# A fused attention and FFN kernel: the prologue's clears, x work, modulation and loads are placed anew

**Profiler page.** The page is one execution under the profiler, slowest core; times in us unless marked ns, Lnnn a source line. Parts: engine busy times, 40 slices in busy tenths (PEclk is TensorE's granted clock), DMA queues, the critical chain, the costliest instruction groups (busy, mean ns, idle before and its releaser), DMA issues.

```text
span 555.1 us, 13734 instructions
## 1 busy us (share of the span) xinstructions
PE 506.8 (91%) x4259; PEld 393.6 (71%) x4259; DVE 432.0 (78%) x1211; ACT 311.4 (56%) x639; POOL 211.2 (38%) x333
## 2 busy tenths in 40 slices
PE   2589999999999999999799899899999999999993
PEld 1357766676766667665466688788788888888893
DVE  7668788888888888888783558879697978787855
ACT  1213577778777777786555354545454554554441
POOL 7741654333334444332320151606152434334221
PEclk9979999999999999999887999999999999999997
DMA  7732033333333222224002000102010100000000
GB/s 227 245 82 77 13 89 91 89 90 88 82 84 87 75 73 72 72 72 114 12 3 59 0 1 2 48 2 48 1 47 0 43 4 23 24 4 25 1 21 19
DMA packets 33654, 30.66 MB, mean 55 GB/s; under 512 B 3223, under 2 KB 32452, under 8 KB 33492
## 3 DMA queue, kind: packets, MB, share of 16 engines
q1 hardware_dynamic: 33620, 30.23, 19.8%
HBM read 10.78 MB, written 2.14 MB: 23 GB/s over the span
## 4 chain that ended last, share of the span: by engine, by line
PE 61%; DVE 26%; issue 5%; ACT 3%; POOL 2%; DMA 1%; DVEq 0%; SPq 0%; ACTq 0%; POOLq 0%
PE smax L850 15%; PE pv L760 11%; PE st L1018 6%; PE smax L1043 4%; PE mx L899 3%; DVE v_blocks L1358 3%; PE pv L799 2%; DVE gen_t L1380 2%; DVE st L1192 2%; PE pv L810 2%; DVE gen_abs L1380 2%; PE st L856 2%; PE my L907 2%; ACT v_blocks L694 2%; DVE row_max L1283 2%
## 5 line engine op out<-in xcount | busy, mean ns | idle before, releaser
L1283 DVE TENSOR_REDUCE row_max<-smax 128x2 f32<-128x512 f32 x256 | 165.3, 684 | 28.8 <-PE smax L850 28.2
L630 ACT ACTIVATE prob<-st 128x512 f32<-128x512 f32 x256 | 140.8, 589 | 60.0 <-PE st L856 59.3
L703 ACT ACTIVATE prob<-smax,vec_cols 128x512 f32<-128x512 f32 x128 | 86.2, 684 | 101.4 <-PE smax L1043 101.4
L1043 PE MATMUL smax<-stacks 128*128 128x512 f32 x384 | 119.8, 420 | 1.3 <-DVE rot_all L1343 1.3
L1018 PEld LDWEIGHTS st<-ew_rot,prob 128*128 128x128 f32 x768 | 99.3, 191 | 21.4 <-ACT prob L703 9.0
L1018 PE MATMUL st<-ew_rot,prob 128*128 128x128 f32 x768 | 102.4, 276 | 8.4 <-ACT prob L703 8.4
L850 PE MATMUL smax<-stacks 60*128 60x256 f32 x512 | 104.6, 316 | 5.3 <-DVE row_max L1283 4.6
L850 PEld LDWEIGHTS smax<-stacks 60*128 60x128 f32 x512 | 72.8, 189 | 46.8 <-DVE row_max L1283 24.5
L856 PE MATMUL st<-stacks 62*128 62x256 f32 x512 | 104.9, 318 | 0.2 <-ACT prob L630 0.2
L1358 DVE SCALAR_TENSOR_TENSOR v_blocks<-st,w_gate,v_blocks 128x128 f32<-128x128 f32 x192 | 53.8, 342 | 28.7 <-PE st L1018 28.5
L856 PEld LDWEIGHTS st<-stacks 62*128 62x128 f32 x512 | 72.6, 189 | 2.8 <-ACT prob L630 1.4
(11 more groups left out here) (217 smaller groups left out, 774.5 us busy)
## 6 DMA issues: line engine op xcount, KB each, us to landing
stacks<-qk_parts SPq DMA_DIRECT2D x128, 128.0 KB, 2.4
w_ffn<-in_w_ffn SPq DMA_DIRECT2D x1, 2051.0 KB, 16.6
gate_b<-mod_dram SPq DMA_DIRECT2D x16, 128.0 KB, 3.0
mod_b<-mod_dram SPq DMA_DIRECT2D x16, 128.0 KB, 3.0
out<-prob SPq DMA_DIRECT2D x8, 256.0 KB, 2.3
stacks<-max_rows SPq DMA_DIRECT2D x64, 8.0 KB
mod_b<-mod_dram SPq DMA_DIRECT2D x16, 64.0 KB, 3.2
w_attn<-in_w_attn SPq DMA_DIRECT2D x1, 768.0 KB, 5.2
```

What stands on the lines that cost most here:

```text
L630: act.activation(prob[:, n % 8, :], st_bank[n % 2][:], ACT.Exp, scale=SCALE).then_inc(exp_done, 1)
L703: act.activation(hid[:, c % 4, :], smax_bank[c % 2][:], ACT.Gelu, bias=b1c[:, c:c + 1]).then_inc(gelu_ok, 1)
L1043: last = pe.matmul(smax_bank[c % 2][:], w1_parts[:, wi, P * c:P * (c + 1)], xn_parts[:, p, xi, :], start=i == 0, stop=i == 2)
L1283: dve.tensor_reduce(row_max[:, (u + 1) % 2, place(n, u + 1)[2], :], smax_bank[n % 2][:].rearrange("p (t k) -> p t k", t=TPB), AX_X, ALU.ma ...
```

**Timings so far.**

| quantity | value |
|---|---|
| time, median of 3 runs | 561.58 us (553.83 to 562.37) |
| profiled execution, its own time | 556.8 us |
| span of the profiled execution | 555.1 us |
| TensorE matmul busy | 506.8 us (91%) |
| VectorE busy | 432.0 us (78%) |
| ScalarE busy | 311.4 us (56%) |
| GpSimd busy | 211.2 us (38%) |

**Reference program.**

```python
mod = (_silu(L0_c) @ L0_wmod).reshape(16, 6, 1, -1)
sa, ca, ga, sb, cb, gb = (mod[:, i] for i in range(6))   # ga, gb: magnitude at least 0.25
h = _layernorm(x) * (1 + ca) + sa
x = x + ga * attention(h)          # softmax over 256 keys, 16 heads
h = _layernorm(x) * (1 + cb) + sb
x = x + gb * ffn(h)
# ffn: layernorm, a dense MLP (128-512-128), 6 experts (128-256-128, top 2 of 6),
# the experts' sum times expm(gens[0]) ... expm(gens[3]), and a sigmoid gate between the two
```

**Change tried.** The clears of `v_blocks`, of `q_stack` 1 and 2 and of `k_stack` 2 go to ScalarE, as activations of a broadcast one with a scale. `k_stack` 1 is cleared by VectorE in step -3, and GpSimd's clears for stack 3 move from step -3 to step -2. The normalised x of batches 0 to 2 is made by VectorE in one operation a tile (it was two GpSimd operations a batch). TensorE makes the two modulation columns that `h_t` needs first; the modulation rows are made between steps -2 and -1, in other banks. In step -1 batch 2's transposes and projections stand ahead of all scores. The FFN weights come in two loads, in steps -2 (second half) and 0 (first half), and x of batches 4 to 15 in step -1, each behind that step's stack transfers.

```diff
@@ SyncE
-            sp.dma_start(x_keep[:, 8:TILES, :], a["x"][8:TILES]...).then_inc(x_in[2], 16)
-            sp.dma_start(w_ffn[:], a["w_ffn"]).then_inc(w_ffn_in, 16)
-            sp.dma_start(eb2[:], a["eb2"]).then_inc(eb2_in, 16)
-            sp.wait_ge(mod_rows_steps, 7)
-            sp.dma_start(mod_dram, mod_rows[:]).then_inc(mod_rows_stored, 16)
...
             def step(b, f, u):
+                if f == -1:
+                    sp.wait_ge(mod_rows_steps, 7)
+                    sp.dma_start(mod_dram, mod_rows[:]).then_inc(mod_rows_stored, 16)
...
                     stack_dma((u + 3) % BUFS)
+                if f == -2:
+                    sp.dma_start(w_ffn[:, CHUNKS * P:], a["w_ffn"][:, CHUNKS * P:]).then_inc(w_ffn_in, 16)
+                    sp.dma_start(eb2[:], a["eb2"]).then_inc(eb2_in, 16)
+                if f == -1:
+                    sp.dma_start(x_keep[:, 8:TILES, :], a["x"][8:TILES]...).then_inc(x_in[2], 16)
+                if f == 0:
+                    sp.dma_start(w1, a["w_ffn"][:, 0:CHUNKS * P]).then_inc(w1_in, 16)
@@ GpSimd
-                    pool.tensor_tensor(xhat[:], x_keep[...], mv[:, :, 0:1]..., ALU.subtract).then_inc(xsub_ok, 1)
-                    pool.wait_ge(xsub_ok, b4 + 1)
-                    pool.tensor_tensor(xhat[:], xhat[:], rstd[:]..., ALU.mult).then_inc(xhat_ok, 1)
-                if f == -4:
-                    pool.memset(q_stack[:, 1].bitcast(F32), 0.0).then_inc(stack_init[1], 1)
-                    pool.memset(v_blocks[:], 0.0).then_inc(v_blocks_clear, 1)
...
-                    pool.memset(q_stack[:, 2].bitcast(F32), 0.0).then_inc(stack_init[2], 1)
+                    if f > -2:
+                        pool.tensor_tensor(xhat[:], x_keep[...], mv[:, :, 0:1]..., ALU.subtract).then_inc(xsub_ok, 1)
+                        pool.wait_ge(xsub_ok, b4 - 2)
+                        pool.tensor_tensor(xhat[:], xhat[:], rstd[:]..., ALU.mult).then_inc(xhat_ok, 1)
@@ ScalarE
-            act.wait_ge(gen_in, 16)
-            act.activation(gen_abs[:], gen[:], ACT.Abs).then_inc(gen_abs_ok, 1)
+            act.wait_ge(const_ok, 2)
+            def fill(dst, value):
+                n = 1
+                for size in dst.shape[1:]:
+                    n = n * size
+                return act.activation(dst, ones[:, 0:1].to_broadcast([P, n]), ACT.Identity, scale=value)
+            fill(v_blocks[:].rearrange("p a t h w -> p (a t h w)"), 0.0).then_inc(v_blocks_clear, 1)
...
             act.activation(c_t[:], mx[:, 0:BATCH], ACT.Identity).then_inc(c_t_ok, 1)
+            fill_stack(q_stack, 1, 0.0)
...
+                    if f == -3 and n == HEADS - 1:
+                        act.wait_ge(gen_in, 16)
+                        act.activation(gen_abs[:], gen[:], ACT.Abs).then_inc(gen_abs_ok, 1)
+                        fill_stack(k_stack, 2, 1.0)
+                        fill_stack(q_stack, 2, 0.0)
@@ TensorE
-            pe.matmul(mx[0:BATCH, 128:128 + 3 * EMB], c_t[:], wmod[:, 3 * EMB:6 * EMB], start=True, stop=True)
-            pe.matmul(my[0:BATCH, 0:EMB], c_t[:], wmod[:, 2 * EMB:3 * EMB], start=True, stop=True)
-            pe.matmul(my[0:BATCH, EMB:2 * EMB], bv_col.to_broadcast([P, BATCH]), wo, start=True, stop=True)
...
+            def modulation_rows():
+                pe.matmul(st_bank[0][0:BATCH, 0:3 * EMB], c_t[:], wmod[:, 3 * EMB:6 * EMB], start=True, stop=True)
...
+                if f == -1:
+                    x_turn_of_batch()
+                    qk_of_batch()
+                    v_of_batch()
...
             def between():
+                modulation_rows()
@@ VectorE
-                        if f == -4:
-                            dve.memset(k_stack[:, 1].bitcast(F32), 1.0).then_inc(stack_init[1], 1)
+                        if f < -1:
+                            dve.wait_ge(rstd_ok, b4 + 1)
+                            need(dve, x_turned, b4)
+                            for t in range(TPB):
+                                last = dve.tensor_scalar(xhat[:, t, :], tile(TPB * b4 + t), mv[:, t, 0:1], rstd[:, t:t + 1], ALU.subtract, ALU.mult)
+                            last.then_inc(xhat_ok, 1)
...
                 if f == -4:
+                    modulation_cols()
+                if f == -2:
                     modulations()
```

More of the change, by code:

```diff
@@ L247, in build @@
             sem(n) for n in ("c_in", "w_attn_in", "vec_in", "bcast_in", "gen_in", "w_ffn_in"))
-        eb2_in = sem("eb2_in")
+        eb2_in, w1_in = sem("eb2_in"), sem("w1_in")
         const_ok, ffn_const, diag_steps, parts_zero, v_blocks_clear = (
@@ L363, in _ @@
             sp.dma_start(x_keep[:, 2:8, :], a["x"][2:8].rearrange("t p e -> p t e")).then_inc(x_in[1], 16)
-            sp.dma_start(x_keep[:, 8:TILES, :], a["x"][8:TILES].rearrange("t p e -> p t e")).then_inc(x_in[2], 16)
-            sp.dma_start(w_ffn[:], a["w_ffn"]).then_inc(w_ffn_in, 16)
-            sp.dma_start(eb2[:], a["eb2"]).then_inc(eb2_in, 16)
-            sp.wait_ge(mod_rows_steps, 7)
-            sp.dma_start(mod_dram, mod_rows[:]).then_inc(mod_rows_stored, 16)
             def max_dma(b, u, r):
@@ L401, in step @@
                     stack_dma((u + 3) % BUFS)
+                if f == -2:
+                    sp.dma_start(w_ffn[:, CHUNKS * P:], a["w_ffn"][:, CHUNKS * P:]).then_inc(w_ffn_in, 16)
+                    sp.dma_start(eb2[:], a["eb2"]).then_inc(eb2_in, 16)
+                if f == -1:
+                    sp.dma_start(x_keep[:, 8:TILES, :], a["x"][8:TILES].rearrange("t p e -> p t e")).then_inc(x_in[2], 16)
+                if f == 0:
+                    sp.dma_start(w1, a["w_ffn"][:, 0:CHUNKS * P]).then_inc(w1_in, 16)
             def load_modulation(q1, r, rows, ready):
@@ L497, in step @@
                     pool.wait_ge(rstd_ok, b4 + 1)
-                    pool.tensor_tensor(xhat[:], x_keep[:, bass.ds(TPB * b4, TPB), :], mv[:, :, 0:1].to_broadcast([P, TPB, EMB]), ALU.subtract).then_inc(xsub_ok, 1)
-                    pool.wait_ge(xsub_ok, b4 + 1)
-                    pool.tensor_tensor(xhat[:], xhat[:], rstd[:].rearrange("p (t o) -> p t o", o=1).to_broadcast([P, TPB, EMB]), ALU.mult).then_inc(xhat_ok, 1)
-                if f == -4:
-                    pool.memset(q_stack[:, 1].bitcast(F32), 0.0).then_inc(stack_init[1], 1)
-                    pool.memset(v_blocks[:], 0.0).then_inc(v_blocks_clear, 1)
[L504 to L510, removed]
-                    pool.memset(q_stack[:, 2].bitcast(F32), 0.0).then_inc(stack_init[2], 1)
[L512 to L519, removed]
+                    if f > -2:
+                        pool.tensor_tensor(xhat[:], x_keep[:, bass.ds(TPB * b4, TPB), :], mv[:, :, 0:1].to_broadcast([P, TPB, EMB]), ALU.subtract).then_inc(xsub_ok, 1)
+                        pool.wait_ge(xsub_ok, b4 - 2)
+                        pool.tensor_tensor(xhat[:], xhat[:], rstd[:].rearrange("p (t o) -> p t o", o=1).to_broadcast([P, TPB, EMB]), ALU.mult).then_inc(xhat_ok, 1)
                 if 0 <= f + 1 < BATCH:
@@ L530, in step @@
                         split_qk(pool, b3)
+                if f == -2:
+                    pool.memset(k_stack[:, 3].bitcast(F32), 1.0).then_inc(stack_init[3], 1)
+                    pool.memset(q_stack[:, 3].bitcast(F32), 0.0).then_inc(stack_init[3], 1)
+                    pool.memset(eb2_t[:], 0.0).then_inc(parts_zero, 1)
+                    pool.memset(gate_parts[:].bitcast(F32), 0.0).then_inc(parts_zero, 1)
+                    pool.memset(diag[:], 1.0).then_inc(ffn_const, 1)
+                    pool.wait_ge(bcast_in, 16)
+                    pool.tensor_scalar(gcb_half[:], gcb[:], 0.5, None, ALU.mult).then_inc(ffn_const, 1)
                 if f == BATCH - 3:
@@ L588, in _ @@
             act.activation(c_exp[:], c_row[:], ACT.Exp, scale=-1.0).then_inc(c_exp_ok, 1)
-            act.wait_ge(gen_in, 16)
-            act.activation(gen_abs[:], gen[:], ACT.Abs).then_inc(gen_abs_ok, 1)
+            act.wait_ge(const_ok, 2)
[5 more added lines that the diff above has]
+            fill(v_blocks[:].rearrange("p a t h w -> p (a t h w)"), 0.0).then_inc(v_blocks_clear, 1)
+            act.wait_ge(v_blocks_clear, 1)
+            for i in range(2):
+                col = OW * i + HDIM
+                last = fill(v_blocks[:].rearrange("p a t (m i) w -> p (a t m) i w", i=2)[:, :, i, col], 1.0)
+            last.then_inc(v_blocks_clear, 1)
             act.wait_ge(c_turned, 1)
@@ L594, in _, with fill_stack @@
             act.activation(c_t[:], mx[:, 0:BATCH], ACT.Identity).then_inc(c_t_ok, 1)
+            def fill_stack(stack, u, value):
+                fill(stack[:, u].rearrange("p m t -> p (m t)"), value).then_inc(stack_init[u], 1)
+            fill_stack(q_stack, 1, 0.0)
             def o_evac(b, r):
@@ L630, in step @@
                         act.activation(prob[:, n % 8, :], st_bank[n % 2][:], ACT.Exp, scale=SCALE).then_inc(exp_done, 1)
-                    if n == SLOT["x_modulate"] and pre:
+                    if n == (0 if f == -1 else SLOT["x_modulate"]) and pre:
```

(54 more changed lines are left out.)

**After the run.** Run time went up by 3.3%.

The changed kernel takes 576.03 us (median of 4 runs, 574.98 to 577.38). The kernel before took 561.98 us in the same comparison (median of 4, 553.83 to 572.67). The ratio is 1.033, with a 95% interval of 1.020 to 1.046: slower by about 14 us of median. Medians here are of all executions; the ratios leave out those that were marked as slow.

The account below looks back on a forecast made before the run. TensorE was taken as the limit almost everywhere, so only the start could shorten: 4.7 us gained less 2 for the x load, about 3 us, giving 558 us, range 550 to 563.

Parts of the forecast that it names:

- a gain of 4.7 us at the start: By the start of step 0: first row maximum about 2 us earlier plus 2.6 us from batch 2's projections, about 4.7 us.
- the late x load: Load issued behind batch 2's stacks, 4 to 6 us to land; VectorE waits 2 to 4 us, some 2 us given back.
- its opening one: Whole kernel: TensorE is the limit almost everywhere, so the change can only shorten the start, before the score loop fills it.
- The first row maximum was to come 2 us earlier: Prologue: of some 6 us from the earlier `h_t`, about 2 us reach the first row maximum, at 33.42 us before.
- the price of the modulation rows: Just ahead of the generator's norm: rows formerly done in the wait for `h_t` now cost some 3 us of VectorE work.
- The 2.6 us of batch 2's projections: Projections leave the score loop: 2.00 and 0.64 us of the chain move into a wait, giving 2.6 us.
- The `h_t` of batch 0: Start: with the clear on ScalarE and modulation columns first, `h_t` comes at about 10.5 us instead of 16.42.

**Why the prediction was wrong.**

The forecast was 558 us (550 to 563): a gain of 4.7 us at the start, less 2 for the late x load. The measured time is 576.03 us, slower by 14. The main cause lies in no term of the forecast. The step that failed first is its opening one, that TensorE is the limit almost everywhere and the change can therefore only shorten the start: 11.1 us were lost in the FFN, far behind the start.

**VectorE's FFN loop now loads instructions anew at every jump back (missing from the forecast; the largest part).** The diff adds eight instructions to VectorE's program ahead of a loop of 261. In the trace of the changed kernel VectorE then waits twice after each of the two jumps back (2.57 and 1.99 us, then 2.41 and 1.92), with one statistics instruction between the two waits and with instruction loads the only transfers in the stretch. The kernel before has no such wait, and 16 instruction loads in the whole execution instead of 25. The waits sum to 8.9 us, and from the first to the seventh FFN block 11.1 us are lost, since the block after each is slow too (30.4 and 30.7 us instead of 29.4). TensorE, short of work meanwhile, is granted 0.66 of its clock from 420 to 430 us and 0.83 from 480 to 500. The proof is two-sided: nine idle instructions ahead of that loop took the changed kernel from 576.03 to 564.64 us, and the same nine ahead of the loop of the kernel before took it from 563.06 to 572.03. The stretch from the first to the seventh FFN block, which leaves out the scatter of the attention part, went from 187.57 to 176.14 us in the first case and from 176.44 to 186.87 in the second. The Trainium skill, page "Runtime: NRT & Kernel Launch", section "Instruction fetch mechanics", says that the instruction memory holds two blocks of 256 instructions (32 KiB in most engines), and that a jump to code outside those two has to fetch it first. The traces agree: the loads after a jump are four, 0.03 MB in all, and a loop of 261 fits into two such blocks unless its head lies in the last few instructions of one; the wait after one statistics instruction is what a boundary just there would look like. Where the boundary lies in the running program no trace shows, so the fit is an inference; that moving the loop by eight instructions brings and removes the waits is shown. The forecast treated added instructions as costing only their own time.

**The first row maximum was to come 2 us earlier; it did not move (33.26 against 33.42 us).** The step that failed is the price of the modulation rows, put at "some 3 us of VectorE work". They took 5.9 us (24.89 to 30.82, where the generators' norm begins), as two small operations stood for 3 us beside GpSimd's clears of stack 3. The change itself had moved those clears from step -3, where GpSimd now idles, to step -2, where the rows now are. The same collision was plain in the trace before: 4.05 us for a `mod_t` operation beside the clear of `v_blocks`. It was read as something the change removes, and not looked for where the change puts things. The 3 us were right for the rows without the clears beside them: they then took 2.8 us (24.60 to 27.39). With the x load and the loop's place mended, moving these clears back brought the two operations from 4.5 to 0.2 and 0.28 us, the first row maximum from 33.49 to 29.82, and the time from 561.84 to 554.04 us. The Trainium skill, page "SBUF — State Buffer", section "SBUF: two separate sides", describes the port pair that VectorE and GpSimd share as an exclusive lock, held for a whole instruction. The traces agree on the blocking: the long VectorE operation ends within 0.1 us after the end of one of GpSimd's clears (15.51 after 15.48 us in the kernel before, 28.73 after 28.66 in the changed one). Who is let in first they do not settle: with the loop shifted and x loaded early, the profile has the VectorE operation start at 24.89 us, ahead of the clear at 25.04, and it was held for 4.52 us all the same.

**The 2.6 us of batch 2's projections, taken out of the scored loop.** They did leave it, but into a loop that then ran at half clock: granted 0.51 from 35 to 50 us, against 0.83 in the profiled execution before. TensorE had waited 3.91 us for the generators ahead of that stretch, where it had waited 2.51. By the end of step -1, where 4.7 us were to be gained, 2.4 had been lost: batch 2's stack transfers were issued at 51.53 us, against 49.16. How much of the lower clock the change causes is open, because the kernel before too has executions with lower clock and longer time, and with nothing changed but nine idle instructions ahead of the FFN it was granted 0.50 from 35 to 50 us. What the move of the projections alone is worth, no run shows.

**The late x load was seen, and its wait was somewhat longer than forecast (6.07 us against 2 to 4).** It was issued at 57.09 us, not near 49.6, because the steps ahead of it had not become earlier, and it landed 8.05 us later, against an estimate of 4 to 6. Issuing it one step earlier gave back 3.9 us alone and 2.8 us with the loop shifted, against the 2 us forecast; the first figure is from four runs that scatter over 7 us. It is not the main cause.

The `h_t` of batch 0 came at 11.09 us (estimate 10.5): the freed engine did what was forecast of it, and the time was lost in the steps behind. With all three losses removed, the rest of the change is worth about 9 us of median against the kernel before (554.04 against 562.91 us), and 5.3 us by the profiled spans (549.8 against 555.1), where 4.7 us were forecast for the start.

**What to carry to other kernels.**

A loop of a few hundred instructions is worth a check after every edit ahead of it: look for idle time ended by "issue" at the loop's head and for instruction loads at the same moment, and shift the loop by a few idle instructions. When a change moves GpSimd's large clears, look what VectorE does in the new place. And when work is pulled out of one wait, ask which of it now stands ahead of the next: here the clears, the rows and the x load each took back part of an early start of 5 us.

**What the runs showed of the hardware.**

- A jump back on VectorE's loop of 261 instructions cost 4.3 us in two waits (2.41 and 1.92), and more than 5.5 us of block time (11.1 us over two jumps), with instruction loads and no semaphore in it. With the same loop eight instructions further on, or eight back, the traces show no such wait.
- Operations of 0.2 and 0.28 us took 1.2, 3.0, 4.0 or 4.5 us beside the same series of clears in four executions of kernels that differ only in other places. What sets which of these it is, the traces do not show.
- The half-clock stretch of TensorE in the prologue varies: granted 0.50 from 50 to 65 us in one kernel's profile and 1.00 in another that differs only by nine idle instructions at the FFN's start, long after. With it, a wait for a load of 1.5 MB was 0.7 or 6.07 us.
